# Order of work on VectorE, ScalarE and GpSimd in a fused two-block transformer: second attention and stage borders

## What was changed

In PC's programs: the transposes of the next input move from steps 5 and 6 to 6 and 7, with their evacuation and split; ScalarE evacuates the denominators behind the exponentials of the group's second tile, where it stood ahead of those of the third; VectorE does the layer-norm moments, the normalisation (now in two halves) and the split of x in other places of its steps, partly behind the rotation. At PC's entry VectorE ropes the first pair, which GpSimd did, and TensorE's wait for the constant ones moves behind the first units. At PC's end the probability sums of the last group are shared by GpSimd (two heads) and VectorE (two heads), and TensorE makes PD's first up product ahead of the last denominators and the second one behind them. In PB the four Gelus of a sequence's branch move from the end of its body behind the first two hidden chunks of the next sequence.

```diff
 STEPS = len(UNITS)
+X_STEPS = (6, 7)
...
             order.append(("D", g - 1))
-        if c in (5, 6):
-            order.append(("X", c - 5))
+        if c in X_STEPS:
+            order.append(("X", c - X_STEPS[0]))
         if t == TT - 1:
...
         c_st, c_exp, c_s01 = sem("c_scores_T"), sem("c_exp"), sem("c_probs_summed")
+        c_s01_dve = sem("c_probs_summed_last")
         c_pv, c_oev, c_sum, c_sev = sem("c_attn"), sem("c_attn_evacuated"), sem("c_denominators"), sem("c_denominators_evacuated")
...
+                def sum_last(t):
+                    heads = slice(0, 2)
+                    done = 6 * (KC * n + KC - 1)
+                    if t == 1:
+                        pool.wait_ge(c_sum, KC * n + KC - 1)
+                    pool.wait_ge(c_exp, 2 * STEPS * n + 2 * (TT * (KC - 1) + t) + 1)
+                    if t > 1:
+                        pool.wait_ge(c_s01, done + t - 1)
+                    pool.tensor_tensor(SUMB[:, heads], PT[:, 0, heads] if t == 1 else SUMB[:, heads], PT[:, t, heads], ALU.add).then_inc(c_s01, 1)
                 def sum_probs(g, t, half):
...
                 if first:
-                    for i in range(2):
-                        rope(i, 0)
-                        rope(i, 1)
+                    for x in range(2):
+                        rope(1, x)
                 for c in range(STEPS):
...
                         rope(i, int(kind == "K"))
-                    if t in (2, 3):
+                    if t in (2, 3) and last and g == KC - 1:
+                        sum_last(t - 1)
+                    elif t in (2, 3):
                         sum_probs(g, t - 1, 0)
...
                         rstd(seq(*nxt))
-                sum_probs(KC - 1, 3, 0)
-                sum_probs(KC - 1, 3, 1)
                 if last:
+                    sum_last(3)
                     add_residual(phase, n)
+                else:
+                    sum_probs(KC - 1, 3, 0)
+                    sum_probs(KC - 1, 3, 1)
...
-            def ln_norm(turn):
+            def ln_norm(turn, tiles=range(TT)):
                 dve.wait_ge(ln_rstd, turn + 1)
-                for t in range(TT):
+                for t in tiles:
                     dve.tensor_scalar(XLN[:, t], XLN[:, t], MV[:, t, 0:1], RSTD[:, t:t + 1], ALU.subtract, ALU.mult).then_inc(ln_v, 1)
...
+                def rope_first(x):
+                    dve.wait_ge(c_shuf, x + 1)
+                    dve.tensor_tensor(ROT[x], ROT[x], SIN_T, ALU.mult).then_inc(c_rsin, 1)
+                    dve.wait_ge(c_rsin, x + 1)
+                    dve.tensor_tensor(QK[:, 0, x], QK[:, 0, x], ROT[x], ALU.add).then_inc(c_rope, 1)
+                def sum_last(t):
+                    heads = slice(2, 4)
+                    if t == 1:
+                        dve.wait_ge(c_sum, KC * n + KC - 1)
+                    dve.wait_ge(c_exp, 2 * STEPS * n + 2 * (TT * (KC - 1) + t) + 2)
+                    if t > 1:
+                        dve.wait_ge(c_s01_dve, t - 1)
+                    dve.tensor_tensor(SUMB[:, heads], PT[:, 0, heads] if t == 1 else SUMB[:, heads], PT[:, t, heads], ALU.add).then_inc(c_s01_dve, 1)
                 if first:
                     rotate(0, 0, 7)
+                    rope_first(0)
                     rotate(0, 1, 6)
+                    rope_first(1)
                     rotate(1, 0, 7)
...
                         ln_moments(seq(*nxt), range(1))
-                    if c == 1:
-                        if not first:
-                            low(n - 1, 2)
-                        ln_moments(seq(*nxt), range(1, 2))
+                    if c == 1 and not first:
+                        low(n - 1, 2)
                     if c == 2:
-                        ln_moments(seq(*nxt), range(2, TT))
-                        ln_variance(seq(*nxt))
-                    if c == 4:
-                        ln_norm(seq(*nxt))
-                        if not first:
-                            normalise(n - 1, 3)
-                    if c == 7:
-                        split_x(seq(*nxt), range(2))
-                    if c == 8:
-                        normalise(n, 0)
-                        split_x(seq(*nxt), range(2, KC))
-                    if c == 12:
-                        normalise(n, 1)
+                        ln_moments(seq(*nxt), range(2, 3))
+                    if c in (4, 5):
+                        ln_norm(seq(*nxt), range(2 * (c - 4), 2 * (c - 3)))
                     if c == 13:
...
-                    if c == 2 and not first:
-                        invert(n - 1, 3)
+                    if c == 1:
+                        ln_moments(seq(*nxt), range(1, 2))
+                    if c == 2:
+                        if not first:
+                            invert(n - 1, 3)
+                        ln_moments(seq(*nxt), range(3, TT))
+                        ln_variance(seq(*nxt))
                     if c == 4 and not first:
+                        normalise(n - 1, 3)
+                    if c == 5 and not first:
                         low(n - 1, 3)
...
                         invert(n, (c - 6) // TT)
+                    if c == 8:
+                        split_x(seq(*nxt))
+                        normalise(n, 0)
                     if c == 12:
+                        normalise(n, 1)
                         low(n, 0)
...
                     normalise(n, 2)
+                    for t in range(1, TT):
+                        sum_last(t)
                     low(n, 2)
...
+            def branch_gelu(n, tiles):
+                for t in tiles:
+                    act.wait_ge(tmp_rdy, TT * seq(PB, n) + t + 1)
+                    act.activation(TMP[PB][t], TMP[PB][t], ACT.Gelu).then_inc(b_gelu, 1)
             def mlp_body(phase, n, first, last):
...
                 for j in range(FC):
+                    if phase == PD and first and j == 0:
+                        act.wait_ge(c_ol, KC * B)
                     act.wait_ge(m_up[phase], FC * n + j + 1)
...
                     since(act, m_down[phase], FC * n + j - 3)
+                    if phase == PD and first and j == 0:
+                        act.wait_ge(c_wo, TT * B)
                     act.activation(HH[j % 4], HID[j % 4], ACT.Identity).then_inc(m_hi[phase], 1)
+                    if phase == PB and not first and j < 2:
+                        branch_gelu(n - 1, range(2 * j, 2 * j + 2))
                     if j == 10 and nxt:
...
                     split_x(*nxt, (phase, n))
-                if phase == PB:
-                    for t in range(TT):
-                        act.wait_ge(tmp_rdy, TT * seq(phase, n) + t + 1)
-                        act.activation(TMP[PB][t], TMP[PB][t], ACT.Gelu).then_inc(b_gelu, 1)
+                if phase == PB and last:
+                    branch_gelu(n, range(TT))
...
                             evacuate_o(n, g - 1)
-                    if t == 2 and g > 0:
-                        evacuate_sums(n, g - 1, 2 * ring_pair(("D", g - 1)))
-                    elif t == 2 and not first:
-                        evacuate_sums(n - 1, KC - 1, 2 * ring_pair(("D", -1)))
                     exponential(c, 0)
                     exponential(c, 1)
+                    if t == 1 and g > 0:
+                        evacuate_sums(n, g - 1, 2 * ring_pair(("D", g - 1)))
+                    elif t == 1 and not first:
+                        evacuate_sums(n - 1, KC - 1, 2 * ring_pair(("D", -1)))
...
                         evacuate_m(g + 1)
-                    if c in (5, 6):
-                        evacuate_y(*nxt, range(2 * (c - 5), 2 * (c - 4)), [2 * ring_pair(("X", k // 2)) + k % 2 for k in range(KC)])
-                    if c in (6, 7):
-                        split_x(*nxt, (phase, n), range(2 * (c - 6), 2 * (c - 5)))
+                    if c in X_STEPS:
+                        evacuate_y(*nxt, range(2 * (c - X_STEPS[0]), 2 * (c - X_STEPS[0]) + 2), [2 * ring_pair(("X", k // 2)) + k % 2 for k in range(KC)])
+                    if c in (7, 8):
+                        split_x(*nxt, (phase, n), range(2 * (c - 7), 2 * (c - 6)))
                     if c in (0, 4) and not first:
...
                     evacuate_o(n, KC - 1)
+                    normalised_hi(n, 2)
                     evacuate_sums(n, KC - 1, 7)
-                    normalised_hi(n, 2)
                     normalised_hi(n, 3)
...
+            def mlp_up(phase, n, j, first):
+                if first:
+                    pe.wait_ge(w_split, 2 * (W_FIRST[phase] + j + 1))
+                    if j < 2:
+                        pe.wait_ge(*((a_ppe, TT * B) if phase == PB else (c_exp, 2 * STEPS * B)))
+                since(pe, m_gelu[phase], FC * n + j - 1)
+                (wh, wl), _ = w_chunk(phase, j)
+                for k in range(KC):
+                    if j == 0:
+                        pe.wait_ge(xl_rdy, KC * seq(phase, n) + k + 1)
```

(42 more changed lines are left out.)

## What the kernel has to compute

```python
# block 1 (PA, PB)
a1, g1, be1, a2, g2, be2 = split(concat(t, c) @ Wc + bc, 6)
h = layernorm(x, ln1_g, ln1_b) * (1 + g1) + be1
Q, K, V = h @ Wq + bq, h @ Wk + bk, h @ Wv + bv
x = x + a1 * (softmax(Q @ K.T / sqrt(512)) @ V)
h = layernorm(x, ln2_g, ln2_b) * (1 + g2) + be2
x = x + a2 * gelu(gelu(h @ W1 + b1) @ W2 + b2)      # W1: 512 x 2048
# block 2 (PC, PD), 16 heads of 32
shift_msa, scale_msa, gate_msa, shift_mlp, scale_mlp, gate_mlp = split(silu(t_emb) @ ada_W + ada_b, 6)
xn = layer_norm(x, norm1_g, norm1_b) * (1 + scale_msa) + shift_msa
q, k, v = heads(xn @ Wq), heads(xn @ Wk), heads(xn @ Wv)
q, k = q * cos + rotate_half(q) * sin, k * cos + rotate_half(k) * sin
x = x + gate_msa * (merge(softmax(q @ k.T * 32 ** -0.5) @ v) @ Wo)
xn = layer_norm(x, norm2_g, norm2_b) * (1 + scale_mlp) + shift_mlp
x = x + gate_mlp * (gelu(xn @ W1) @ W2)
```

## Baseline

| what | us |
|---|---|
| median of 3 runs (2996.82 to 3000.85) | 2997.68 |
| the profiled execution's own time | 2997.23 |
| its span | 2995.4 |
| PE busy in the span (95%) | 2855.5 |
| DVE busy (42%) | 1270.3 |
| ACT busy (32%) | 950.4 |
| POOL busy (29%) | 871.2 |
| 1440 to 1562, inside PC: PE / DVE / POOL busy | 114.62 / 77.72 / 86.43, granted clock 1.00 |
| 1562 to 1685, inside PC: PE / DVE / POOL busy | 115.99 / 76.58 / 84.67, granted clock 0.97 |
| 2236 to 2290, PC to PD: PE / DVE / POOL busy | 44.07 / 19.91 / 19.37, granted clock 0.91 |

### One profiled run, no edit

The page is one execution under the profiler, slowest core; times in us unless marked ns, Lnnn a source line. Parts: engine busy times, 40 slices in busy tenths (PEclk is TensorE's granted clock), DMA queues, the critical chain, the costliest instruction groups (busy, mean ns, idle before and its releaser), DMA issues.

```text
span 2995.4 us, 38774 instructions
## 1 busy us (share of the span) xinstructions
PE 2855.5 (95%) x14525; PEld 2024.9 (68%) x14525; DVE 1270.3 (42%) x1910; ACT 950.4 (32%) x1415; POOL 871.2 (29%) x521
## 2 busy tenths in 40 slices
PE   7999999999999999988999999999979999999998
PEld 5888887788888888743444444444437888888887
DVE  5444544532222222455666566666664222122121
ACT  1232232233323333324333433334342222222221
POOL 0010000011101111056676767676771000000000
PEclk9999999999999999999999999999999999999999
DMA  5312113411011111110011010110114110111100
GB/s 201 134 46 91 46 46 119 141 53 46 8 38 46 46 46 49 53 46 26 9 57 39 25 53 11 53 57 7 57 54 131 67 46 2 44 46 46 46 32 15
DMA packets 107148, 162.72 MB, mean 54 GB/s; under 512 B 17488, under 2 KB 34104, under 8 KB 107080
## 3 DMA queue, kind: packets, MB, share of 16 engines
q1 hardware_dynamic: 107080, 161.80, 15.8%
HBM read 127.62 MB, written 33.88 MB: 54 GB/s over the span
## 4 chain that ended last, share of the span: by engine, by line
PE 85%; DVE 6%; issue 4%; ACT 2%; DMA 1%; POOL 1%; SPq 0%; DVEq 0%; ACTq 0%; POOLq 0%
PE psum L1096 24%; PE psum L1098 22%; PE psum L1097 22%; PE psum L1366 4%; PE psum L1355 4%; PE psum L1383 3%; PE psum L1148 2%; DVE work L652 1%; DVE row_max_heads L814 1%; PE psum L1369 1%; PE psum L1390 1%; DVE pe_operands L758 1%; PE psum L1120 1%; ACT work L937 1%; ACT pe_operands L995 0%
## 5 line engine op out<-in xcount | busy, mean ns | idle before, releaser
L1096 PE MATMUL psum<-pe_operands 128*128 128x512 f32 x3200 | 1290.1, 403 | 60.0 <-DVE work L804 26.6
L1098 PE MATMUL psum<-pe_operands 128*128 128x512 f32 x3200 | 1253.1, 392 | 0.0
L1097 PE MATMUL psum<-pe_operands 128*128 128x512 f32 x3200 | 1252.5, 391 | 0.0
L1096 PEld LDWEIGHTS psum<-pe_operands 128*128 128x128 f32 x3200 | 603.2, 188 | 359.2 <-issue 151.4
L1098 PEld LDWEIGHTS psum<-pe_operands 128*128 128x128 f32 x3200 | 603.2, 189 | 130.1
L1097 PEld LDWEIGHTS psum<-pe_operands 128*128 128x128 f32 x3200 | 604.5, 189 | 114.7
L758 DVE TENSOR_TENSOR pe_operands<-work,pe_operands 128x512 fp32r<-128x512 f32 x256 | 187.6, 733 | 1012.8 <-ACT pe_operands L995 1012.8
L814 DVE TENSOR_REDUCE row_max_heads<-psum 128x2 f32<-128x1024 f32 x256 | 300.5, 1215 | 229.7 <-PE psum L1355 229.5
L1047 ACT ACTIVATE probabilities_T<-psum 128x1024 f32<-128x1024 f32 x256 | 248.3, 1023 | 460.1 <-PE psum L1369 435.4
L490 POOL TENSOR_TENSOR work<-work 128x512 f32<-128x512 f32 x128 | 170.8, 1353 | 736.2 <-DVE work L785 403.5
L519 POOL TENSOR_TENSOR probability_sums<-probability_sums,probabilities_T 128x1024 f32<-128x1024 f32 x128 | 307.2, 2428 | 9.1 <-ACT probabilities_T L1047 9.1
(11 more groups left out here) (96 smaller groups left out, 1735.8 us busy)
## 6 DMA issues: line engine op xcount, KB each, us to landing
work<-in_x SPq DMA_DIRECT2D x16, 1024.0 KB, 6.6
work<-x_after_a SPq DMA_DIRECT2D x16, 1024.0 KB, 6.8
weight_stage<-in_W SPq DMA_DIRECT2D x64, 256.0 KB, 3.1
work<-x_after_b SPq DMA_DIRECT2D x16, 1024.0 KB, 5.7
work<-x_after_c SPq DMA_DIRECT2D x16, 1024.0 KB, 5.7
conditioning_weights<-in_Wc SPq DMA_DIRECT2D x6, 2048.0 KB, 12.5
work<-gates SPq DMA_DIRECT2D x32, 256.0 KB, 6.2
x_after_a<-work SPq DMA_DIRECT2D x8, 1024.0 KB, 4.3
```

Source lines behind the costliest of these rows:

```text
L1096: pe.matmul(out, xh, wh, start=start, stop=False)
L1097: pe.matmul(out, xh, wl, start=False, stop=False)
L1098: return pe.matmul(out, xl, wh, start=False, stop=stop)
```

## Timing with the edit

Change in run time: +0.98%.

The changed kernel took 3028.86 us (median of 4 runs, 3025.61 to 3031.59) against 2999.26 us for the kernel before (4 runs, one more than in the table above): ratio 1.0098, 95% interval 1.0081 to 1.0116. It is about 30 us slower; 2961 us was forecast.

A forecast was written before the change was run, and what follows sets the result against it. TensorE bounds the kernel, so only its waits count: 20 - 2 + 5 + 5 + 6.5 = 34.5 us, plus perhaps 2 from the clock. 2997.7 - 36.5 is about 2961 us, between 2946 and 2976 8 times in 10.

The forecast's parts named there:

- The transposed chunks of the next input a step later: Second attention: step 8's scores need a bank the second chunk pair holds; new wait about 2.1 us, 8 times, 17 lost.
- VectorE's split of x in one piece at step 8: Second attention: no term in the sum; named only in the way to end slower, if the later chunks delay it.
- the way to end slower: Later chunks delay VectorE's split ahead of next maxima and rotation: 5 us more per sequence, about 3001 us; slower: 0.02.
- The earlier evacuation of the denominators: Second attention: removes each sequence's last "issue" wait for ScalarE (15.6 us in 10), about 15 gained.
- The halved layer normalisation: Second attention: halves, each behind one step's maxima, hide nearly all of the 26.6 us wait for the rotation; 20 us gained.
- Entry and MLP border: Entry: ones' wait behind first products, VectorE ropes first pair, 5 us; first block's MLP borders: Gelus moved, 5 of 11.9.
- Exit: Second attention's end: two up products fill the 5.9 us wait for GpSimd's sums, VectorE takes half; 6.5 us gained.
- The clock: Whole kernel: fewer drops to the lower clock give perhaps 2 us more.

## Afterwards

### Why the prediction was wrong

The main cause: four placements in the second attention made TensorE wait later in each sequence, and behind three of these waits its clock fell to half. With three of them put back as they were, and for the fourth a copy on ScalarE moved ahead again, all else of the change kept, the kernel went from 3028.9 to 2949.9 us, which is 79 us less and 49 below the kernel before. So the change's other parts were worth some 50 us, and these four cost 79. The forecast had charged 17 for them; the other 62 are most of the 68 us between 2961 and 3028.9.

- **The transposed chunks of the next input a step later, forecast as 17 us lost.** The mechanism was right and the wait's size too: with the second pair of chunks at step 7, the scores of step 8 waited 2.11 us (forecast 2.1) for its evacuation, since they take a bank that the pair holds. What was missed is the clock: behind this wait it stood at 0.50. With the chunks a step earlier again the kernel took 3003.9 us, 25.0 less, of which the clock can be up to 11.9 us (the fall of the clock sum, 2 us times 1 - granted clock, added up over 2 us windows).
- **VectorE's split of x in one piece at step 8, forecast to cost nothing.** This is the step that failed first. A delay of the next maxima by the split was named only as the way to end slower, on the condition that the later chunks delay the split, with a chance of 0.02. The condition had no part in it: with the chunks a step earlier again the wait stayed. The four operations took 3.57 us, with the normalisation of group 0 (0.68 us) behind them; the next maxima started late, and the transposed scores, which need the bank those maxima read, waited 1.98 us, again with a clock drop. Putting the split back as well took another 22.4 us off (3003.9 to 2981.5), though a 0.81 us wait came back with it.
- **The normalisation of group 1 behind the rotation at step 12.** The prediction left it out, so it stood at nothing. It delayed the maxima of step 13, for which TensorE waited 1.19 us, at full clock. Put ahead of the rotation again it gave 8.3 us alone, and 10.5 with the two above undone.
- **The earlier evacuation of the denominators, forecast as 15 us gained.** The wait that it was to remove went (from 15.6 us to 4.9, and to 0.9 with the chunks a step earlier). But it was counted only where it helps, at step 6. It stands in step 13 too, ahead of a copy on ScalarE on which VectorE's low part and then the rotation hang; TensorE waited 2.1 to 2.2 us for that in seven of the eight sequences. With that copy ahead of the evacuation the kernel went from 2971.0 to 2949.9 us, 21.1 less (uncertain by 2 to 3 us).
- **The halved layer normalisation, forecast as 20 us gained.** Right in mechanism and about in size, by the waits; no run undid it alone. Before, TensorE waited 26.6 us in 17 times for the rotation, of which the eight waits behind the normalisation are 20.7 us; the 0.8 us waits, behind the moments of the layer norm, are the rest in the main. With the four placements mended all of it together was 2.1 us in 8 times. In the kernel as changed this was hidden by the 2.22 us at step 13, which are put down to the same line.
- **Entry and MLP border, forecast as 5 and 5.** Right in sum: the first scores of the second attention came 11.4 us earlier. In the last MLP sequence the same product already started 7.1 us earlier (at 1232.0 instead of 1239.1 us), so the borders gave about 7 and the entry about 4. TensorE's waits for the low parts from 500 us to the first scores fell from 9.5 to 4.3 us. At the entry the 6.8 us wait for the ones became one of 2.2 us for the operand split, and the wait for the roping grew, from 2.8 us for GpSimd's to 4.1 for VectorE's; no run shows what VectorE's roping is worth.
- **Exit, forecast as 6.5 gained.** From the last product of the probabilities with the values to the end it lost 3.7 us. The sums were halved, but VectorE's half stood behind the normalisation of group 2, which waits some 5 us for a DMA, so the last denominators still waited 5.76 us (5.92 before), now with an up product ahead of them. With VectorE's sums ahead of that normalisation the wait was 0.63 us and the kernel 6.1 us faster; the stretch took 747.3 us then, against 749.8 before the change, so even so it gained 2.5 and not 6.5. Why not more is open.
- **The clock, forecast as 2 gained.** Wrong in sign. The sum of 2 us times (1 - granted clock) from 1240 to 2330 us went from 23.8 to 47.8 us, and fell to 35.9, 22.2, 18.8 and 15.3 as the four placements were mended one after the other. The prediction priced new waits by their length. Those of about 2 us cost 3.1 us each (25.0 over 8 sequences), 2.8 (22.4 over 8) and 3.0 (21.1 over 7). The last of them loses less by the clock than the first two: without the other three it fell behind the 2.22 us in only three of six middle sequences, and the clock sum fell by 3.5 us when it went.

In short, the prediction followed each moved operation to the wait that it left, and only one of them to the place where it landed.

### What to carry to other kernels

An operation moved behind the one that TensorE waits for is not out of the way: it now stands ahead of the next step's work of the same engine. Before a move is priced, follow each bank or buffer that the next step takes back to its last reader, and ask whether that reader now stands behind the moved work, in every step where the move applies. Where TensorE is above 90% busy, price a new wait of about 2 us at more than its length if rows show half clock behind waits of that size; here it was 2.8 to 3.1 us.

### What the runs showed of the hardware that was not expected

- Waits of 1.96 to 2.22 us, with TensorE busy on both sides, were followed by half clock in 17 of 18 cases in the six middle sequences of the changed kernel. In the kernel before, waits of 2.61 and 1.86 us, some ten microseconds apart, dropped it in two of its six middle sequences only (at 1576 and 1936 us). With three of the placements put back, the same wait of 2.22 us dropped it in three of six. So the size of the wait alone doesn't decide it. What does was not tried.
- The same VectorE subtraction takes different times. In the changed kernel, at 1636.17 us, beside a GpSimd multiply that itself ran long, and at 1645.26 us, with GpSimd idle:

```profile
1636.17 1.78 DVE L862 TENSOR_TENSOR pe_operands<-work,pe_operands 128x512 fp32r<-128x512 f32 x1
...
1645.26 0.69 DVE L862 TENSOR_TENSOR pe_operands<-work,pe_operands 128x512 fp32r<-128x512 f32 x1 [5.03 <-ACT pe_operands L1083]
```

```profile
1635.77 1.64 POOL L509 TENSOR_TENSOR work<-work 128x512 f32<-128x512 f32 x1 [0.30 <-DVE work L820]
...
1647.27 1.28 POOL L509 TENSOR_TENSOR work<-work 128x512 f32<-128x512 f32 x1 [8.20 <-DVE work L820]
```

1.78 against 0.69 us, and 1.64 against 1.28 for GpSimd. The Trainium skill, "SBUF — State Buffer", Who interferes with whom, says that a VectorE instruction with two SBUF inputs contends with a GpSimd instruction that reads SBUF; these rows agree. So a move that puts such an operation beside GpSimd's work can make it longer as well as later.
